# Query stage of a linear-attention layer: the attended product as three float32r products

**Profiler page.** How to read it: one execution, slowest core, us unless ns; L and a number is a source line. 1 busy time by engine, 2 the same in 40 slices (tenths; PEclk the granted TensorE clock), 3 DMA queues, 4 the chain that set the end, 5 groups by cost and what they waited for, 6 DMA issues and landing times.

```text
span 1590.1 us, 21395 instructions
## 1 busy us (share of the span) xinstructions
PE 1482.6 (93%) x6852; PEld 1193.3 (75%) x6853; DVE 847.6 (53%) x1678; ACT 727.8 (46%) x1410; POOL 432.5 (27%) x348
## 2 busy tenths in 40 slices
PE   5899999999999999997987999999994999999992
PEld 4688888888888888876875778877773777777772
DVE  3676766757758668678776577763310111111114
ACT  2454655556556565564225567773331223232320
POOL 4321221311312213227871022220275011111113
PEclk8999999999999999998998999998997999999996
DMA  7201001001001001005322200009121000000004
GB/s 199 86 0 67 1 1 66 0 0 66 0 0 66 0 0 54 1 1 197 125 103 74 103 27 26 26 7 394 37 69 7 24 33 33 33 30 33 30 27 168
DMA packets 42441, 88.03 MB, mean 55 GB/s; under 512 B 11603, under 2 KB 31072, under 8 KB 39072
## 3 DMA queue, kind: packets, MB, share of 16 engines
q1 hardware_dynamic: 34016, 66.75, 11.9%
q0 software_dynamic: 8384, 20.76, 4.1%
HBM read 58.35 MB, written 20.75 MB: 50 GB/s over the span
## 4 chain that ended last, share of the span: by engine, by line
PE 82%; DVE 6%; POOL 4%; ACT 3%; issue 2%; DMA 2%; SPq 0%; ACTq 0%; DVEq 0%; POOLq 0%
PE bank L663 15%; PE bank L665 14%; PE bank L664 14%; PE bank L905 14%; PE bank L921 8%; PE bank L655 5%; PE bank L831 3%; POOL slots_x L573 2%; POOL slots_a L577 2%; PE bank L913 2%; PE bank L637 1%; PE bank L630 1%; PE bank L646 1%; DVE hres L1718 1%; PE bank L822 1%
## 5 line engine op out<-in xcount | busy, mean ns | idle before, releaser
L1620 DVE TENSOR_TENSOR h<-bank,sg 128x352 f32<-128x352 f32 x110 | 57.7, 524 | 362.5 <-ACT sg L1227 362.4
L1367 DVE TENSOR_TENSOR hTl<-hTr,hTh 128x512 fp32r<-128x512 f32 x192 | 203.8, 1083 | 56.4 <-ACT hTh L1035 56.1
L479 POOL TENSOR_TENSOR ares<-an,rows_mem 128x1024 f32<-128x1024 f32 x24 | 84.4, 3515 | 481.1 <-DVE an L1335 480.6
L905 PE MATMUL bank<-wall,xT 128*128 x624 | 197.4, 459 | 0.0
L1032 ACT ACTIVATE hTr<-bank,colv 128x512 f32<-128x512 f32 x192 | 131.9, 687 | 121.7 <-PE bank L665 120.2
L663 PE MATMUL bank<-hTh,w2h 128*128 128x512 f32 x384 | 155.7, 405 | 7.3 <-DVE w2l L1367 6.4
L663 PE MATMUL bank<-aTh,w1h 128*128 128x512 f32 x384 | 152.1, 396 | 0.0
L665 PE MATMUL bank<-hTh,w2l 128*128 128x512 f32 x384 | 150.6, 392 | 0.0
L664 PE MATMUL bank<-hTl,w2h 128*128 128x512 f32 x384 | 150.5, 392 | 0.0
L665 PE MATMUL bank<-aTh,w1l 128*128 128x512 f32 x384 | 149.9, 390 | 0.0
L905 PEld LDWEIGHTS bank<-wall,xT 128*128 128x128 f32 x624 | 112.6, 190 | 49.7
(11 more groups left out here) (236 smaller groups left out, 2897.9 us busy)
## 6 DMA issues: line engine op xcount, KB each, us to landing
wall<-in_we SPq DMA_DIRECT2D x7, 2176.0 KB, 23.2
w1r<-in_w1T SPq DMA_DIRECT2D x6, 1024.0 KB, 4.9
w2r<-in_w2T SPq DMA_DIRECT2D x6, 1024.0 KB, 4.8
slots_x<-rows_mem POOLq DMA_DIRECT2D x39, 128.0 KB, 2.2
rT<-slots_x SPq DMA_DIRECT2D x39, 128.0 KB, 2.0
hnTh<-hnh SPq DMA_DIRECT2D x32, 128.0 KB, 2.0
hnTl<-hnl SPq DMA_DIRECT2D x32, 128.0 KB, 2.0
tok_hl<-stg POOLq DMA_DIRECT2D x16, 256.0 KB, 2.4
```

The lines of the kernel that those rows point to most:

```text
L479: pool.tensor_tensor(ares[b][:], an[b][:], ln1row[:, 0, ds(l * D, D)].unsqueeze(1).to_broadcast([P, GT, D]), ALU.mult)\
L905: mm = pe.matmul(gub[2 * half + k][:, 0:FH], xT1[j % 2][:, kc, :], columns(w, base, (k * KD + kc) * FI + half * FH, FH), start=(kc == 0), ...
L1367: dve.tensor_tensor(part, whole, high_part, ALU.subtract).then_inc(ok, 1)
L1620: dve.tensor_tensor(h[:, half * FH:(half + 1) * FH], gub[2 * half + 1][:, 0:FH], sg[half][:], ALU.mult)\
```

**Starting point.**

| what | value |
|---|---|
| median of 3 runs | 1592.35 us |
| the profiled execution's own time | 1591.97 us |
| its span | 1590.1 us |
| busy share of the span | PE 93%, PEld 75%, DVE 53%, ACT 46%, POOL 27% |
| mean granted TensorE clock | 0.968 |
| attended product L831, first to last start | 919.5 to 1072.6 us |

**Task.**

```python
x = layernorm(h)                       # (2048, 256)
q, k, v = proj(Wq), proj(Wk), proj(Wv)
qp = softmax_kernel(q, P, is_query=True)
kp = softmax_kernel(k, P, is_query=False)
k_cumsum = kp.sum(axis=-2)
D_inv = 1.0 / jnp.einsum('bhnm,bhm->bhn', qp, k_cumsum)
ctx = jnp.einsum('bhnm,bhne->bhme', kp, v)
out = jnp.einsum('bhme,bhnm,bhn->bhne', ctx, qp, D_inv)
h = h + (out.reshape(n, H * DH) @ Wo + bo)
```

**Change tried.** The attended product takes both operands as a float32r high part and a float32r remainder, and is made of three float32r products (high by high, high by low, low by high) through the helper `split_product` that other products already use. ScalarE's eviction of the turned features now writes the high part, and VectorE subtracts it from the bank to get the low part, for each step; the same is done once for `cmat`. TensorE waits for the low parts. The new tiles take the place of an unused stretch of the buffer.

```diff
-        sb("vroom", [P, 3376])
+        qTl = [sb(f"qTl{i}", [P, 4, P], F32R) for i in range(2)]
+        cml = sb("cml", [P, NP, D], F32R)
+        sb("vroom", [P, 304])
...
-        cmat = sb("cmat", [P, NP, D])
+        cmh = sb("cmh", [P, NP, D], F32R)
...
-        qT = [sb(f"qT{i}", [P, 4, P]) for i in range(2)]
+        qTh = [sb(f"qTh{i}", [P, 4, P], F32R) for i in range(2)]
...
             def attended(i, j):
                 b, hf = j // 2 % 2, j % 2
-                pe.wait_ge(qT_ok, i * 4 + (j + 1))
+                pe.wait_ge(qTl_ok, i * 4 + (j + 1))
                 if hf == 0:
                     pe.wait_ge(h2_ok, i * 2 + (j // 2 + 1))
                 for p in range(4):
-                    mm = pe.matmul(bank[6 + b][:, 0:D], qT[hf][:, p, :], cmat[:, hf * 4 + p, :],
-                                   start=(hf == 0 and p == 0), stop=(hf == 1 and p == 3))
+                    mm = split_product(bank[6 + b][:, 0:D],
+                                       ((qTh[hf][:, p, :], qTl[hf][:, p, :]), (cmh[:, hf * 4 + p, :], cml[:, hf * 4 + p, :])),
+                                       hf == 0 and p == 0, hf == 1 and p == 3)
...
                 if j == 2:
-                    pe.wait_ge(c_ok, 4)
+                    pe.wait_ge(cl_ok, 4)
...
-                act.activation(cmat[:, 2 * k:2 * k + 2, :].rearrange("p a n -> p (a n)"), bank[cmat_bank[k]][:], ACT.Copy)\
+                act.activation(cmh[:, 2 * k:2 * k + 2, :].rearrange("p a n -> p (a n)"), bank[cmat_bank[k]][:], ACT.Copy)\
                     .then_inc(c_ok, 1)
...
-                act.activation(qT[j % 2][:].rearrange("p a n -> p (a n)"), bank[4 + j % 2][:], ACT.Copy).then_inc(qT_ok, 1)
+                act.activation(qTh[j % 2][:].rearrange("p a n -> p (a n)"), bank[4 + j % 2][:], ACT.Copy).then_inc(qT_ok, 1)
...
+            def features_low(i, j):
+
+                hf = j % 2
+                dve.wait_ge(qT_ok, i * 4 + (j + 1))
+                dve.tensor_tensor(qTl[hf][:].rearrange("p a n -> p (a n)"), bank[4 + hf][:],
+                                  qTh[hf][:].rearrange("p a n -> p (a n)"), ALU.subtract).then_inc(qTl_ok, 1)
...
             for j in range(1, 4):
                 exponents(0, j - 1)
+                if j == 1:
+                    for k in range(4):
+                        dve.wait_ge(c_ok, k + 1)
+                        dve.tensor_tensor(cml[:, 2 * k:2 * k + 2, :].rearrange("p a n -> p (a n)"), bank[cmat_bank[k]][:],
+                                          cmh[:, 2 * k:2 * k + 2, :].rearrange("p a n -> p (a n)"), ALU.subtract)\
+                            .then_inc(cl_ok, 1)
+                if j == 3:
+                    features_low(0, 0)
                 if j >= 2:
                     features(0, j - 2)
             with dve.Fori(1, NT // 2) as i:
...
                     exponents(i, j - 1)
+                    features_low(i, j - 3)
                     features(i, j - 2)
...
             exponents(last, 3)
+            features_low(last, 1)
             features(last, 2)
             residual(last, 0)
             pair_stats(last + 1, 0)
+            features_low(last, 2)
             features(last, 3)
+            features_low(last, 3)
             residual(last, 1)
```

More of the change, by code:

```diff
@@ L302, in build @@
         ct_done, ct_ok, kc_done, kc_ok = sem("ct_done"), sem("ct_ok"), sem("kc_done"), sem("kc_ok")
-        c_done, c_ok = sem("c_done"), sem("c_ok")
+        c_done, c_ok, cl_ok, qTl_ok = sem("c_done"), sem("c_ok"), sem("cl_ok"), sem("qTl_ok")
         q_done, qdd_done, qsq_ok, aq_step, qm_ok = sem("q_done"), sem("qdd_done"), sem("qsq_ok"), sem("aq_step"), sem("qm_ok")
```

**Forecast.** TensorE set the pace before; after the change VectorE would bound the loop, 18.9 over 18.6 us a period before waits. Loop plus 1, fill plus 0.5, drain plus 1.5 made plus 3 us: 1595.2 us, range 1588.5 to 1600.0.

**After the run.** Change in run time: +0.18%.

The changed kernel takes 1595.63 us, the median of 20 runs (1593.01 to 1597.38), against 1592.15 us for the kernel before (20 runs, 1590.31 to 1593.93). The ratio is 1.0018, with a 95% interval of 1.0011 to 1.0025: a small but clear loss, of 1.8 to 4.0 us. The kernel before was measured again beside the kernels of the experiments and then had medians of 1592.68 and 1591.91 us, so a difference between medians of different sets of runs holds to about half a microsecond. The profiled execution took 1595.88 us and its span is 1593.9 us.

A forecast was written before the change was run, and what follows sets the result against it.

The forecast's parts named there:

- TensorE gives back 0.28 us a step: Query stage: three float32r products (0.36 us) replace one f32 product (0.43 us) per chunk, so a step takes 4.64 us.
- One subtraction costs about 0.68 us: VectorE, each loop step: subtracting 128x512 out of a bank costs about the 681 ns reduction; four add 2.7 us a period.
- VectorE would be above TensorE, 18.9 over 18.6 us a period: Query loop, four steps: VectorE needs 15.0 + 1.2 + 2.7 = 18.9 us, TensorE 18.6 us.
- VectorE's order makes both wait, some 0.9 us in the light step: Loop: TensorE waits for features in residual-carrying steps; VectorE waits 0.9 us for the attended product in the step between.
- The loop loses 1 us: Query loop: a period grows from 19.7 to about 19.8 us, plus 0.1, or 1 us over the loop.
- The fill, the steps ahead of the loop, loses 0.5 us: VectorE-bound fill: four subtractions for the output matrix add 0.5 us.
- The drain loses 1.5 us: Drain: low parts stand between turned features and attended product, delaying the last features by 1.5 us.
- the sum of plus 3 us: Whole kernel: loop 1 us, fill 0.5 us and drain 1.5 us together make it 3 us slower.
- The strongest way to the other side: Query stage: VectorE's waits absorb the subtractions, 32 steps give 0.28 us each, 1583.5 us; faster by over 0.2% given 0.18.

**Why the forecast of 1595.2 us came out at 1595.63.**

The main cause: the change gives TensorE less to do and adds a subtraction in every step of VectorE's row, and VectorE had room for it on average but not where it stands. A period of four steps takes 20.2 us instead of 19.9, though TensorE has 1.2 us less to do in it, and the drain, where the last three half tiles leave the stage, takes 14.6 us instead of 12.0. With the subtraction left out and the three float32r products kept, the kernel takes 1583.2 us, 9.5 us less than before. With the subtraction kept and the f32 product put back it takes 1601.6 us, 8.9 us more than before. Both together give the measured 1595.6: on top of the split products the subtraction costs 12.4 us (1595.6 - 1583.2), and on top of the subtraction they give back 6.0 us (1601.6 - 1595.6); with each kernel held against the kernel before of its own set of runs these are some 13 and 5.4.

Point by point:

- **TensorE gives back 0.28 us a step: right in kind, 0.31 where nothing waits.** A float32r product of 256 columns was put at 0.12 us; it starts every 0.118 us. The Trainium skill, "TensorE: Matmul & The Clock Gate", section "Wait — 56ns, not 53.3ns?", has columns divided by 2.4 GHz plus about 2.5 ns at the upper clock, so by estimate 109 ns for 256 columns. The trace is 9 ns above that, and the measurement decides.
- **One subtraction costs about 0.68 us, as a reduction of the same size: its record is 687 ns, its cost is less.** The next operation starts 0.60 us after it, so four cost 2.4 us a period and not 2.7. The Trainium skill, "SBUF — State Buffer", section "Who interferes with whom", says that a VectorE instruction with two SBUF inputs contends with a GpSimd instruction that reads SBUF. The traces agree: the small operation `qm`, with both inputs in SBUF, is held and ends 0.01 to 0.03 us after GpSimd's multiplication of exponentials and key sums. The subtraction has one input in a bank, and whether the multiplication would hold it no run shows, as the two overlap by 0.05 us at most.
- **VectorE would be above TensorE, 18.9 over 18.6 us a period: not so, the two are level.** This is the term that was mis-sized. VectorE was busy 111.2 us of 130, so 17.2 us of the period of 20.16; with the 1.2 us of gaps between its own small operations that is 18.4 us. TensorE's four steps without a wait, 4 x (4.92 - 0.31), are 18.4 us too. The forecast left out two things: the 0.60 us of a subtraction, and that `qm`, which in the kernel before is held in some steps (269 ns on average), is not held in the loop after (167 ns), which gives VectorE 0.4 us a period back. From the 15.3 us before (99.5 of 130 us, over a period of 19.9) plus 2.4 minus 0.4 are 17.3.
- **VectorE's order makes both wait, some 0.9 us in the light step: the mechanism is right, the size too small.** VectorE's waits at the residual are 1.22 us there and 0.39 us at the other, 1.6 us a period, and TensorE's 20.2 us are 1.7 above its 18.4. What TensorE waits for is also not only the features, as was forecast: its longest wait of a period, 0.67 us in the heaviest step, is the one for the low part. With the residual moved behind the features in one step and behind the exponents in the other, the same work has a period of 19.5 us instead of 20.2, no wait at the residual, and 1589.8 us: less than the 1591.9 us of the kernel before in the same set of runs.
- **The loop loses 1 us: 1.0 from the first transposes to the last of the loop, but by errors that cancel.** TensorE before was said never to pause, and the loop was put at 19.7 us a period; it was 19.9, because one step in four already waited for the features by some 0.3 us, which windows of overlapping records do not show. The period after was put at 19.8; it is 20.2, as VectorE's load was put 0.5 us too high and the waits 0.8 us too low.
- **The fill, the steps ahead of the loop, loses 0.5 us: wrong, 0.0.** From VectorE's last copy of the context matrix to the first transposes are 10.48 us before (905.79 to 916.27) and 10.49 after (906.05 to 916.54). The four subtractions for the output matrix take 2.4 us, but VectorE had stood idle for 2.08 us at that place, so they delay it by 0.3 us; and its next `qm` had been held by GpSimd's multiplication anyway.
- **The drain loses 1.5 us: too small, 2.6.** The missing term is the clock. TensorE now waits 2.4 us for a low part where it waited 1.3 us, some 2 us after another wait of 0.5 us, and the granted clock then falls from 2.4 to 1.2 GHz for some 3.5 us, which by one minus the clock, times the length, is 1.7 us. By this count the drain would have lost 0.9 us without it (2.6 - 1.7), so the delay of the low parts was put too high and the clock was left out. With the drain's three subtractions left out there is no fall, and the drain takes 11.3 us.
- **Not in the forecast at all:** the stage after it reached its first scatter 1.7 us sooner than in the kernel before. The low clock there, which comes while TensorE makes the router's products of 8 columns and the expert weights are loaded, cost 6.8 us before and 5.1 us after, in one trace each. The kernel without the drain's subtractions has the long fall again (6.9 us), and its median of 1593.8 us is 1.8 below that of the changed kernel and not the 3.4 us of its shorter drain.

So the sum of plus 3 us came near the measured 3.5 (1.8 to 4.0) in part by luck. Its parts were 1.0, 0.5 and 1.5 us for loop, fill and drain; the marks give 1.0, 0.0 and 2.6, then minus 1.7 in the next stage, and 1.9 us up to the first scatter. Another 0.3 us lie ahead of the first mark and 1.6 us behind the first scatter in the two traces compared. Behind it single traces of the six kernels differ by up to 2 us, and nothing here tells the cause.

The strongest way to the other side was that VectorE's waits take the subtractions in and TensorE gives back 0.28 us in each of 32 steps, 1583.5 us (1583.4 by these numbers). The kernel without the subtraction takes 1583.2 us, but that the two agree is luck: its query stage is 7.5 us shorter than before, not 9, and 1.7 us come from the shorter fall of the clock in the next stage. The condition did not hold: VectorE's waits at the residual fell from 3.5 to 1.7 us a period and not to zero.

**What to carry to other kernels.**

Before work is moved to an engine that is idle a quarter of the time, ask when it is idle: if its idle time is one wait for the engine that is being relieved, count the moved work per step and not per period, and look for the light step in which both will still wait. Moving the wait in that engine's order (here the residual behind the features) was worth 5.8 us (1595.6 to 1589.8) and turned the loss of 3.5 us into a gain of 2.1. Read what an added operation costs from start to start, not from its record (0.60 against 0.69 us). Count the drain by itself, as there each added operation stands in line, and a TensorE wait that grows there can cost a stretch at the lower clock on top.

**What the runs showed of the hardware.**

- In the drain, TensorE's clock fell to 1.2 GHz in the three kernels in which it waited 2.3 to 3.0 us for the low part (2.38, 2.29 and 3.00 us), and stayed at 2.4 GHz in the three in which its longest wait there was 1.32, 1.34 and 0.73 us. Each fall cost 1.7 us by one minus the clock, times the length. At the lower clock a float32r product of 256 columns started every 0.21 us instead of 0.118.
- A later fall of the clock comes in all six kernels 2.6 to 4.6 us after TensorE begins the router's 64 products of 8 columns each, and ends 2.1 to 4.6 us after it begins the next products of 352 columns. It falls in the load of the expert weights, at 418 to 442 GB/s, but the clock is back at 2.4 GHz while that load still goes on; no run separates the two. It cost either 5.1 to 5.2 us or 6.8 to 6.9 us. It was the short one in all three kernels with a fall in the drain, but also in the kernel without any subtraction, which had none. These are single traces, and what chooses between the two costs was not settled.
- The VectorE operation `qm`, of 8 elements a partition, took 167 ns alone and up to 0.94 us when it met GpSimd's multiplication. Each time it took longer than 0.2 us it ended 0.01 to 0.03 us after the multiplication.
- A VectorE subtraction of 512 elements a partition has a record of 687 ns, but the next operation starts 0.60 us after it.
